# Rotary embedding in a small language-model layer: the sum of the cos and sin products moves from VectorE into TensorE's transposes

## The chip, the core and the metric

The kernel runs on one core of one Trainium2 chip. Such a core has five engines that run their own instruction streams and meet only at semaphores: TensorE (PE, matrix products and transposes), VectorE (DVE), ScalarE (ACT), GpSimd (POOL) and SyncE (SP, which issues transfers). TensorE reads SBUF and writes PSUM, an accumulator memory in banks of 512 float32 per partition. The metric is the time of one execution on the device, in microseconds (us).

## What is computed

The input is 16 rows of 128 tokens. The layer embeds the tokens and normalizes them, adds causal attention with 6 heads of 32 to the stream (width 192; queries, keys and values come from low-rank products), and adds a feed-forward part of hidden width 768 whose weights are masked mixtures. The part that the change concerns is the rotary embedding of queries and keys, ahead of the scores:

```python
def _rot(x):
    h = x.shape[-1] // 2
    return jnp.concatenate([-x[..., h:], x[..., :h]], axis=-1)
cos, sin = _rope_tables(Tt, HD)
q = q * cos + _rot(q) * sin
k = k * cos + _rot(k) * sin
att = jnp.einsum('bhqd,bhkd->bhqk', q, k) / math.sqrt(HD)
```

## The kernel before

Work goes row by row (one row is 128 tokens, a token to a partition), and every engine runs the same software pipeline: a step t handles a different stage for each of several rows. In step t the queries, keys and values of row t are made, scores, softmax and the transposes of the probabilities belong to row t-1, the product with the values to row t-2, the output product to row t-3, the second layer norm to row t-4; the embedding and its two norms run up to four rows ahead. Steps -4 to 4 are written out, steps 5 to 11 are one hardware loop of seven trips (`Fori`), and steps 12 to 19 are written out again. The early steps also compute the mixed weights of the feed-forward part (on POOL, ACT and DVE beside the rows), the late ones begin its hidden layer; after them the feed-forward part runs to the end, mostly on TensorE.

The order on each engine is the order in which `step(t)` writes it; nothing is reordered by a planner. What matters here, with the names that the rows below use:

- TensorE in a step: the qkv products of row t into `ps_qkv` (line 796, which waits until ACT has copied the `qkT` and `x1T` of the step before), mask and scores of row t-1 into `ps_s` (829, 833), the output product (846), probabilities times values into `ps_pv` (858), then transposes alone: `qk` of row t (867, four of 96 columns of `qk` each), the normed row t+1 (876, three), `o` of row t-2 (890, two, which wait for DVE), the second norm's row (901, three) and the probabilities `p` of row t-1 (910, six, which wait for ACT's exponentials).
- DVE in a step: the three normalizations (574), statistics, the low parts (580), then the rotary embedding of row t, the maxima of the scores `nmax` (649), reciprocal and scaling of `o` (657, 661, which wait for line 858), the residual sum (668) and two statistics.
- ACT in a step: high parts (440), the values `vaug` (472, after the rotary products), the six exponentials (445, after `nmax`), and the copies out of PSUM in the order `x1T` (490), `qkT` (497), `pT` (504), `oT`, `x2T`.
- POOL in a step: scale and shift of a row (287, 289), three inverse deviations (353, 355), the embedding sum (276, 279, 282); in the early steps also the gathers of token rows (328) and the low parts of weights (388, 392).

The rotary embedding itself is four DVE instructions. Lines 633, 635 and 637 read `ps_qkv` and write `cos_part` (queries and keys times the cos table, 128 x 384) and the two halves of `sin_part`; line 642 adds the two into `qk`. The semaphores are `rope_parts` (three counts for a row), `qk_done` (the sum is there) and `qkT_ps` (the transposes are done).

## Time and profile before

| what | value |
|---|---|
| median of 3 runs | 237.37 us (236.05 to 237.65) |
| the profiled execution | 234.96 us, its span 233.1 us |
| PE busy in the span | 195.8 us (84%) |
| DVE busy | 169.8 us (73%) |
| ACT, POOL busy | 107.3 us (46%), 110.1 us (47%) |
| mean granted TensorE clock | 0.963 of full speed |

Times in rows are microseconds from the start of the span. PE is TensorE's matrix work, PEld its weight loads, which overlap it. A row of the timeline is one instruction, or several alike that follow one another (`x4`): start, length, engine, line, what it wrote and read, and in brackets the idle time of the engine just before it with what ended it. Matmuls are pipelined, so the length of a group contains the latency of its last member; the distance from one group's start to the next one's is what the group costs the engine.

### The profile page before, as it was taken

How to read it: one execution, taken by the hardware profiler on the slowest of the kernel's cores; microseconds unless marked ns; L12 is line 12 of the kernel's file. 1: busy time of each engine (PE TensorE's matmuls, PEld its weight loads, DVE VectorE, ACT ScalarE, POOL GpSimd, SP SyncE). 2: the span in 40 equal slices, each digit the busy share in tenths (PEclk: the TensorE clock that was granted, in tenths of full speed). 3: DMA queues.
4: the chain of work that ended last, by engine and by line, in shares of the span. 5: the costliest groups of instructions: out<-in, count | busy, mean ns of one | idle time of the engine just before them, and what ended most of it. 6: DMA issues, size and time to landing. Idle time of an engine off the chain costs nothing. (4 is left out here: it accounts for less than half of the span.)

```text
span 233.1 us, 4473 instructions
## 1 busy us (share of the span) xinstructions
PE 195.8 (84%) x1300; PEld 166.6 (71%) x1300; DVE 169.8 (73%) x429; ACT 107.3 (46%) x284; POOL 110.1 (47%) x204
## 2 busy tenths in 40 slices
PE   0698696799797988998899989989576999999875
PEld 0675575578696967786777778767454998898774
DVE  0788679977978888988899887643489748576563
ACT  2354146367284477447645765563534423232200
POOL 3846799989897765586555530011195000000000
PEclk9999999959987999999999999999979999999999
DMA  6590010100100000000000000000000001002021
GB/s 164 119 327 17 18 34 1 38 17 17 37 0 1 0 0 0 0 0 0 0 0 3 0 1 3 0 0 4 0 0 0 3 0 67 0 0 67 0 87 51
DMA packets 4991, 6.28 MB, mean 27 GB/s; under 512 B 761, under 2 KB 4153, under 8 KB 4978
## 3 DMA queue, kind: packets, MB, share of 16 engines
q1 hardware_dynamic: 3794, 3.90, 5.4%
q0 software_dynamic: 768, 1.57, 2.6%
q10 hardware_dynamic: 416, 0.64, 1.1%
q8 instruction: 7, 0.11, 0.2%
q14 instruction: 6, 0.05, 0.1%
HBM read 4.54 MB, written 1.57 MB: 26 GB/s over the span
## 5 line engine op out<-in xcount | busy, mean ns | idle before, releaser
L445 ACT ACTIVATE p<-ps_s,nmax 128x128 f32<-128x128 f32 x96 | 26.6, 376 | 23.2 <-DVE nmax L649 23.2
L353 POOL TENSOR_TENSOR ve<-mv,eps_sb 128x1 f32<-128x1 f32 x48 | 11.1, 232 | 51.8 <-DVE mv L569 51.6
L355 POOL TENSOR_TENSOR rstd<-ve,half_neg 128x1 f32<-128x1 f32 x48 | 28.1, 586 | 3.8
L796 PE MATMUL ps_qkv<-wqkv_hi,x1T 128*128 128x288 f32 x96 | 21.8, 341 | 4.5 <-ACT qkT L497 4.4
L921 PE MATMUL ps_s<-w_parts,hT_hi 128*128 128x384 f32 x72 | 22.0, 359 | 2.3 <-DVE hT_lo L706 1.3
L858 PEld LDWEIGHTS ps_pv<-vaug,pT 128*128 128x128 f32 x192 | 23.5, 192 | 0.1
L858 PE MATMUL ps_pv<-vaug,pT 128*128 128x33 f32 (+1 forms) x192 | 22.9, 270 | 0.0
L580 DVE TENSOR_TENSOR x_parts<-x,x_parts 128x192 fp32r<-128x192 f32 x32 | 15.0, 496 | 9.7 <-ACT x_parts L440 9.7
L574 DVE TENSOR_SCALAR x<-H,mv,rstd 128x192 f32<-128x192 f32 (+1 forms) x32 | 14.6, 458 | 10.2 <-POOL rstd L355 10.2
L796 PEld LDWEIGHTS ps_qkv<-wqkv_hi,x1T 128*128 128x128 f32 x96 | 16.4, 217 | 7.4 <-ACT x1T L490 6.1
L704 DVE CAST hT_hi<-h_act 128x512 fp32r<-128x512 f32 x24 | 11.8, 491 | 12.7 <-PE ps_pv L923 12.7
L524 ACT ACTIVATE h_act<-ps_qkv,b 128x512 f32<-128x512 f32 x16 | 10.9, 689 | 18.0 <-DVE hT_lo L706 13.2
L328 POOL DMA_INDIRECT H<-in_tok_table,ids_seg_sb x16 | 16.1, 1007 | 6.3 <-issue 3.6
L472 ACT COPY vaug<-ps_qkv 128x192 f32<-128x192 f32 (+1 forms) x16 | 5.1, 320 | 30.2 <-DVE sin_part L637 30.2
L706 DVE TENSOR_TENSOR hT_lo<-h_act,hT_hi 128x512 fp32r<-128x512 f32 x24 | 18.1, 756 | 0.8
L923 PE MATMUL ps_s<-w_parts,hT_lo 128*128 128x192 f32 x72 | 18.1, 251 | 0.0
L567 DVE BATCH_NORM_STATS2 bn<-H 128x6 f32<-128x192 f32 (+1 forms) x48 | 17.0, 353 | 0.9
L910 PE MATMUL ps_s<-ident,p 128*128 128x128 f32 x96 | 15.7, 303 | 1.1 <-ACT p L445 1.1
L867 PE MATMUL ps_qkv<-ident,qk 128*96 128x128 f32 x64 | 10.9, 298 | 6.7 <-DVE qk L642 6.7
L796 PE MATMUL ps_qkv<-x2T,w_hi 128*128 128x512 f32 (+1 forms) x48 | 14.5, 410 | 1.8 <-ACT h_act L524 1.8
L921 PEld LDWEIGHTS ps_s<-w_parts,hT_hi 128*128 128x128 f32 x72 | 13.5, 188 | 3.5 <-DVE hT_lo L706 2.8
L846 PE MATMUL ps_ow<-wo_sb,oT 96*128 96x192 f32 x64 | 14.6, 351 | 1.1 <-ACT x2T L516 1.1
(126 smaller groups left out, 491.6 us busy)
## 6 DMA issues: line engine op xcount, KB each, us to landing
w<-in_w_fc SPq DMA_DIRECT2D x1, 1152.0 KB, 5.5
out<-H SPq DMA_DIRECT2D x3, 384.0 KB, 2.6
w<-in_w_proj SPq DMA_DIRECT2D x1, 576.0 KB, 7.0
rows_sb<-in_rows_in SPq DMA_DIRECT2D x1, 480.0 KB, 5.9
out<-H SPq DMA_DIRECT2D x4, 96.0 KB, 1.6
proj_sb<-in_qkv_low_rank ACTq DMA_DIRECT2D x1, 324.0 KB, 5.2
H<-in_tok_table,ids_seg_sb POOLq DMA_INDIRECT x16, 2.8
pos_rope_sb<-in_pos_rope ACTq DMA_DIRECT2D x1, 160.0 KB, 2.4
```

Source lines behind the costliest of these rows:

```text
L328: pool.indirect_dma_start(out=row(H, b), out_offset=None, in_=tok_table, in_offset=bass.IndirectOffsetOnAxis(ap=ids_sb[:, b:b + 1], axis=0))\
L355: pool.tensor_tensor(rstd[k][:, :], ve[k][:, :], half_neg[:, :], ALU.pow)\
L445: e = act.activation(p[:, h * T:(h + 1) * T], s_bank[h // 2][:, (h % 2) * T:(h % 2 + 1) * T], ACT.Exp, bias=nmax[:, h:h + 1])
L567: dve.bn_stats(bn[k][:, :], x).then_inc(bn_done[k], 1)
L574: dve.tensor_scalar(dst, x, mv[k][:, 0:1], rstd[k][:, 0:1], ALU.subtract, ALU.mult)\
L580: return dve.tensor_tensor(dst[:, D:2 * D].bitcast(f32r), x[:, :], dst[:, 0:D], ALU.subtract)
L706: dve.tensor_tensor(hT["lo"][:, w], x, hT["hi"][:, w].bitcast(fp32), ALU.subtract)\
L796: mm = pe.matmul(dst, lhsT(k, rows, part), rhs(k, rows, part), start=(i == 0), stop=(i == len(PARTS) - 1))
L858: mm = pe.matmul(ps_pv[:, h * VW:(h + 1) * VW], pT[:, s * T:(s + 1) * T], vaug[:, bass.ds(b * (HEADS * VW) + h * VW, VW)], start=True, sto ...
L910: mm = pe.transpose(s_bank[h // 2][:, (h % 2) * T:(h % 2 + 1) * T], p[:, h * T:(h + 1) * T], ident[:, :])
L921: pe.matmul(ps_y[r][:, 0:2 * D], hT["hi"][:, w], w1_parts[:, 2 * m * D:(2 * m + 2) * D], start=(m == 0), stop=(m == HC - 1), skip_group_ch ...
L923: mm = pe.matmul(ps_y[r][:, 0:D], hT["lo"][:, w], w1_parts[:, 2 * m * D:(2 * m + 1) * D], start=False, stop=(m == HC - 1), skip_group_chec ...
```

## The change

The DVE instruction of line 642, its tensor `qk` and its semaphore `qk_done` go. TensorE transposes `cos_part` and `sin_part` instead of `qk`: for each of the four column groups, the transpose of the cos part begins a sum in PSUM (`start=True`) and the transpose of the sin part is added to it (`stop=True`). So a step has eight transposes there instead of four, they wait for `rope_parts` and not for `qk_done`, and DVE's `cos_part` of the next row waits until the transposes of this one are done (`qkT_ps`).

```diff
-        qk = sb("qk", [T, 2 * D])
-        qk_done = sem("qk_done")
...
                     if later(t, 0):
-                        dve.wait_ge(qk_done, b)
+                        dve.wait_ge(qkT_ps, b)
                     dve.tensor_tensor(heads(cos_part), heads(qkv), table(cos_sb, whole), ALU.mult)\
                        .then_inc(rope_parts, 1)
...
-                    dve.wait_ge(rope_parts, 3 * b + 3)
-                    if later(t, 0):
-                        dve.wait_ge(qkT_ps, b)
-                    dve.tensor_tensor(qk[:, :], cos_part[:, :], sin_part[:, :], ALU.add).then_inc(qk_done, 1)
...
-                    pe.wait_ge(qk_done, b + 1)
+                    pe.wait_ge(rope_parts, 3 * b + 3)
                     for c in range(4):
-                        mm = pe.transpose(ps_qk[0:KH, c * T:(c + 1) * T], qk[:, c * KH:(c + 1) * KH], ident[:, :])
+                        dst, part = ps_qk[0:KH, c * T:(c + 1) * T], slice(c * KH, (c + 1) * KH)
+                        pe.matmul(dst, cos_part[:, part], ident[:, :], start=True, stop=False, is_transpose=True)
+                        mm = pe.matmul(dst, sin_part[:, part], ident[:, :], start=False, stop=True,
+                                       is_transpose=True)
                     mm.then_inc(qkT_ps, 1)
```

DVE in the loop, from the cos product to the reciprocal, before (an ISA row sets up a wait or an address):

```order
L633 TENSOR_TENSOR cos_part<-ps_qkv,pos_rope_sb 128x384 [waits qk_done,qkv_ps]
L635 TENSOR_TENSOR sin_part<-ps_qkv,pos_rope_sb 128x12x16
L637 TENSOR_TENSOR sin_part<-ps_qkv,pos_rope_sb 128x12x16
L639 ISA
L642 TENSOR_TENSOR qk<-cos_part,sin_part 128x384 [waits qkT_ps,rope_parts]
L648 ISA [waits s_ps]
L649 TENSOR_REDUCE nmax<-ps_s 128x6 [waits p_done]
L657 RECIPROCAL rsum<-ps_pv 128x6 [waits pv_ps]
```

and after:

```order
L631 TENSOR_TENSOR cos_part<-ps_qkv,pos_rope_sb 128x384 [waits qkT_ps,qkv_ps]
L633 TENSOR_TENSOR sin_part<-ps_qkv,pos_rope_sb 128x12x16
L635 TENSOR_TENSOR sin_part<-ps_qkv,pos_rope_sb 128x12x16
L642 ISA [waits s_ps]
L643 TENSOR_REDUCE nmax<-ps_s 128x6 [waits p_done]
L651 RECIPROCAL rsum<-ps_pv 128x6 [waits pv_ps]
```

The maxima now follow the sin products directly, and the wait for the transposes has moved up to the cos product.

TensorE in the same loop, from the last product with the values to the transposes of `o`, before:

```order
L858 MATMUL ps_pv<-vaug,pT 128x33
L867 MATMUL ps_qkv<-ident,qk 96x128 [waits qk_done]
L867 MATMUL ps_qkv<-ident,qk 96x128 x3
L872 REGISTER_ALU
L876 MATMUL ps_qkv<-ident,x_parts 128x128 [waits v_done,x1_done]
L876 MATMUL ps_qkv<-ident,x_parts 128x128 x2
L890 MATMUL ps_pv<-ident,o 96x128 [waits o_done]
```

and after:

```order
L862 MATMUL ps_qkv<-ident,cos_part 96x128 [waits rope_parts]
L863 MATMUL ps_qkv<-ident,sin_part 96x128
L862 MATMUL ps_qkv<-ident,cos_part 96x128
L863 MATMUL ps_qkv<-ident,sin_part 96x128
L862 MATMUL ps_qkv<-ident,cos_part 96x128
L863 MATMUL ps_qkv<-ident,sin_part 96x128
L862 MATMUL ps_qkv<-ident,cos_part 96x128
L863 MATMUL ps_qkv<-ident,sin_part 96x128
L869 REGISTER_ALU
L873 MATMUL ps_qkv<-ident,x_parts 128x128 [waits v_done,x1_done]
L873 MATMUL ps_qkv<-ident,x_parts 128x128 x2
L887 MATMUL ps_pv<-ident,o 96x128 [waits o_done]
```

Four transposes more stand ahead of those of `x_parts` and `o`; nothing else on TensorE has moved.

## Rows read from the trace of the kernel before

**Rows 1.** Busy time by stretch: stretch, length, engines' busy us (instructions), granted clock, transfers.

```profile
45.00:54.90 9.90, 9.48 (x57) 7.82 (x57) 7.31 (x17) 5.86 (x18) 8.84 (x16) 0.66 0.07 20
...
96.00:104.00 8.00, 7.19 (x62) 6.03 (x61) 6.81 (x20) 4.66 (x14) 5.10 (x12) 1.00 0.00 0
...
181.00:221.00 40.00, 39.63 (x225) 35.79 (x223) 25.99 (x56) 12.39 (x18) 0.00 (x0) 1.00 0.06 20
```

**Rows 2.** Timeline of DVE, one trip of the loop, rotary part to rotary part.

```profile
94.23 0.54 DVE L633 TENSOR_TENSOR cos_part<-ps_qkv,pos_rope_sb 128x384 f32<-128x384 f32 x1
...
94.96 0.34 DVE L637 TENSOR_TENSOR sin_part<-ps_qkv,pos_rope_sb 128x192 f32<-128x192 f32 x1
95.34 0.93 DVE L642 TENSOR_TENSOR qk<-cos_part,sin_part 128x384 f32<-128x384 f32 x1
96.19 0.94 DVE L649 TENSOR_REDUCE nmax<-ps_s 128x6 f32<-128x768 f32 x1
97.06 0.18 DVE L657 RECIPROCAL rsum<-ps_pv 128x6 f32<-128x6 f32 x1
...
102.12 0.54 DVE L633 TENSOR_TENSOR cos_part<-ps_qkv,pos_rope_sb 128x384 f32<-128x384 f32 x1
```

**Rows 3.** Timeline of PE, the same trip, and the first product after the loop.

```profile
91.99 0.64 PE L796 MATMUL ps_qkv<-wqkv_hi,x1T 128*128 128x288 f32 x3 [0.48 <-ACT qkT L497]
...
95.24 1.43 PE L858 MATMUL ps_pv<-vaug,pT 128*128 x12
96.50 0.62 PE L867 MATMUL ps_qkv<-ident,qk 128*96 128x128 f32 x4
96.95 0.49 PE L876 MATMUL ps_qkv<-ident,x_parts 128*128 128x128 f32 x3
97.78 0.42 PE L890 MATMUL ps_pv<-ident,o 128*96 128x128 f32 x2 [0.33 <-DVE o L661]
...
98.48 0.92 PE L910 MATMUL ps_s<-ident,p 128*128 128x128 f32 x6
...
123.56 0.64 PE L796 MATMUL ps_qkv<-wqkv_hi,x1T 128*128 128x288 f32 x3 [0.48 <-ACT qkT L497]
```

**Rows 4.** Timeline of ACT, the same trip.

```profile
97.25 1.66 ACT L445 ACTIVATE p<-ps_s,nmax 128x128 f32<-128x128 f32 x6 [1.50 <-DVE nmax L649]
98.77 0.52 ACT L490 CAST x1T<-ps_qkv 128x384 fp32r<-128x384 f32 x1
```

**Rows 5.** Groups by line in the loop (84.1 to 123.5): count, busy us, mean ns.

```profile
L867 PE MATMUL ps_qkv<-ident,qk 128*96 128x128 f32 x20 | 3.1, 277 | 0.0
```

**Rows 6.** Timeline of all engines in the steps before the loop.

```profile
28.15 1.09 PE L867 MATMUL ps_qkv<-ident,qk 128*96 128x128 f32 x4 [2.12 <-DVE qk L642]
...
28.66 0.43 POOL L353 TENSOR_TENSOR ve<-mv,eps_sb 128x1 f32<-128x1 f32 x1 [0.98 <-DVE mv L569]
...
29.03 0.85 PE L876 MATMUL ps_qkv<-ident,x_parts 128*128 128x128 f32 x3
...
42.58 1.95 POOL L388 TENSOR_TENSOR w_lo<-w,w_hi 128x384 fp32r<-128x384 f32 x2
42.76 2.19 DVE L642 TENSOR_TENSOR qk<-cos_part,sin_part 128x384 f32<-128x384 f32 x1
...
44.48 0.92 POOL L287 TENSOR_TENSOR H<-H,rows_sb 128x192 f32<-128x192 f32 x1
...
45.01 0.64 PE L867 MATMUL ps_qkv<-ident,qk 128*96 128x128 f32 x4 [1.29 <-DVE qk L642]
...
49.97 0.43 DVE L574 TENSOR_SCALAR x<-H,mv,rstd 128x192 f32<-128x192 f32 x1 [1.37 <-POOL rstd L355]
```

**Rows 7.** Timeline after the loop: three starts on PE, and POOL's line 287 in the loop.

```profile
92.47 0.60 POOL L287 TENSOR_TENSOR H<-H,rows_sb 128x192 f32 x1
...
139.03 0.64 PE L796 MATMUL ps_qkv<-wqkv_hi,x1T 128*128 128x288 f32 x3 [0.48 <-ACT qkT L497]
...
146.27 0.64 PE L796 MATMUL ps_qkv<-wqkv_hi,x1T 128*128 128x288 f32 x3 [0.37 <-ACT qkT L497]
...
151.62 0.42 PE L890 MATMUL ps_pv<-ident,o 128*96 128x128 f32 x2 [0.23 <-DVE o L661]
```

## The prediction, written before the changed kernel ran

> **What bounds the kernel now.** I read the busy time by stretch first [rows 1]. From 181 to 221 us TensorE is busy 39.63 of 40 us; this is the feed-forward part, which the change doesn't touch, so all that it can win or lose lies before about 155 us. In the loop (96 to 104) TensorE is busy 7.19 of 8.00 us and DVE 6.81, and the granted clock is full: two engines are close to full, and the sum of busy time can't say which sets the pace. So next comes the timeline of one trip, engine by engine.
>
> DVE [rows 2]: from one cos product to the next it takes 102.12 - 94.23 = 7.89 us. The add runs from 95.34 to 96.27, the maxima start at 96.19: the reader is to see that `nmax` starts when DVE is free of the add, and not when the scores are there. ACT [rows 4] confirms it: it had been idle for 1.50 us when the exponentials began, released by `nmax`. TensorE [rows 3]: four trips lie between the products at 91.99 and 123.56, again 7.89 us each, and TensorE stands still twice in a trip, 0.33 us for `o` from DVE and 0.48 us for ACT's copy of `qkT`. ACT reaches that copy only behind the exponentials, and these wait for `nmax`. So DVE's instruction stream sets the pace of the loop, the add is in it, and TensorE has a little air.
>
> Before the loop it is otherwise: in 45 to 54.9 POOL is busy 8.84 of 9.90 us [rows 1], and DVE waits 1.37 us for one of POOL's deviations [rows 6]. There POOL sets the pace.
>
> **What the change removes.** In a trip the add holds DVE from 95.34 to 96.19, 0.85 us to the next start [rows 2]. The gap ahead of it goes too: the second sin product starts at 94.96 and ends at 95.30, and since `nmax` began 0.08 us before the add had ended, I let it begin 0.08 us before the sin product ends, at 95.22. That is 0.97 us earlier; DVE alone would need 6.92 us for a trip.
>
> **What it adds.** Four transposes on TensorE. The four of line 867 start at 96.50 and the next group at 96.95 [rows 3]: 0.45 us for four, 0.11 each, though one alone lasts 0.277 us [rows 5]. I take 0.45 us for the four new ones. An accumulating transpose does not occur in this trace. The low end is nothing at all, if they would fit in TensorE's idle time of 0.81 us in a trip; the high end is the whole length of 0.277 us for each, 1.11 us. I take 0.45 because these are transposes of the same shape.
>
> What stands behind them on TensorE is everything else of the trip. Without any wait, TensorE needs 4.96 us from the first product to the transposes of `x_parts` (91.99 to 96.95), 0.33 for these (three at 0.11), 0.70 for the transposes of `o` and of the second norm (97.78 to 98.48), and 0.77 for the six of `p` (0.92 less one length of 0.28 over five is 0.13 each) [rows 3, 5]: 6.76 us. With 0.45 it is **7.21**.
>
> The wait that moves: DVE's cos product now waits for the transposes of the row before. In a trip these end at about 97.6 (96.50 + 0.62 + 0.45), and the next cos product is due at 101 or later: nothing waits. TensorE's own wait for `rope_parts` is no later than its wait for the sum was.
>
> **What is late next.** With DVE a microsecond ahead, its reciprocal runs into the products with the values, which end 4.68 us after the first product of the trip (96.67 - 91.99) [rows 3]. From there the circle closes over two trips: reciprocal to the next cos product 5.06 us, cos product to `nmax` 0.99 (1.96 less 0.97) [rows 2], `nmax` to exponentials 1.06, exponentials to the copy of `x1T` 1.52 (97.25 to 98.77), that copy to the next first product 1.11 (98.77 to 91.99 + 7.89) [rows 2 to 4]. The sum is 14.42 us for two trips, **7.21** for one. A third path, the longer transposes up to the copy of `x1T`, gives 5.90 + 1.11 = 7.01 us. Three limits so close together won't be met exactly; I choose **7.35**, and keep 6.92 (DVE alone) and 7.54 as ends. The latter is TensorE's present busy time, 7.89 less the 0.81 it stands still, plus 0.45. Of 0.97 us removed, a trip keeps 0.54. Six of the seven trips count so: **-3.2 us** (ends -5.8 and -2.1). The first trip I count with the steps before it.
>
> **Steps before the loop.** There are six adds, at most 2.19 us long, where POOL's work on the weights runs beside [rows 6]. Little of that comes back, since POOL has no wait to lose: near 50 us DVE would only wait longer than 1.37 us. What POOL does gain: at 28.66 it had waited 0.98 us for DVE's statistics behind an add; I take 0.8 of that, somewhat less than the 0.85 that an add holds DVE in the loop. And where its line 287 met the add it took 0.92 us [rows 6] instead of 0.60 in the loop [rows 7], 0.32 more; the row stands for three such meetings, and with a smaller one of line 276 they give about 1.1. Near 28 us TensorE's transposes take 0.22 each, twice the time (28.15 to 29.03 for four), so four more cost what the earlier start returns. I take **-1.9 us**; the ends are -0.8 (the first gain alone) and -3.5 (DVE's steps return half of their adds).
>
> **Steps after the loop.** From 139.03 to 146.27 a step takes 7.24 us [rows 7], which is TensorE's limit already; there the gain is about nothing. The two steps from 123.56 [rows 3] to 139.03 take 15.47; I give them 0.4. In the last step with transposes TensorE stood idle 0.23 us ahead of line 890 at 151.62; the 0.45 us in front of it lack 0.2 of cover. Together **-0.2 us**, ends +0.5 and -1.0.
>
> The sum is -5.3 us. Against the profiled execution, 234.96, this is 229.7. That execution was 2.4 us faster than the median of the three runs shown, so I put the same difference on the median: 237.37 - 5.3, about **232.0 us**.
>
> **Rivals.**
>
> *The pairs don't pipeline.* The sin transpose adds to the columns that the cos transpose has just written. If it waits for that one's end, the four cost 1.11 us and TensorE's trip is 6.76 + 1.11 = 7.87: the loop stays at 7.89, three steps after it lose 0.6 each, and the early 1.9 remain: about 237.3, no change. For it: no accumulating transpose in the trace. Against it: the products of line 796 accumulate five deep, three of 288 columns in 0.64 us [rows 3], with no sign of such a wait. It decides from 1.13 us for the four, where TensorE alone reaches 7.89. Chance 0.11.
>
> *The clock falls.* Transposes replace nothing on TensorE; they lengthen a stretch, from 96.50 to the end of the trip, that holds nothing else. If the granted clock fell in it to the level of 1.2 GHz, the transposes would take 0.22 us each, as at 28.15 [rows 6]: 22 in a trip, 0.11 more each, 2.4 us, and a trip would go to 9.6, slower by 1.7: seven trips make +12, less 1.9, about 247 us. It decides from 0.54 us in a trip, that is from a quarter of the transposes. For it: the clock was down to 0.66 in 45 to 54.9 [rows 1], just after TensorE had waited 1.29 us at the transposes [rows 6]. Against it: that was a wait, and the change takes that wait's cause away; in the loop 18 transposes in a trip, with 0.33 us of waiting among them, run at a clock of 1.00. Chance 0.06. The Trainium skill, "TensorE: Matmul & The Clock Gate", Part 4 (PE-mode transpose), speaks for this rival: it says that work in transpose mode isn't counted as activity in the way products are, so that the full clock doesn't engage for it. By that rule the loop's clock should have suffered already; the granted 1.00 in 96 to 104 [rows 1] disagrees, and I side with the row.
>
> *DVE keeps the pace.* The new transposes vanish in TensorE's idle time and a trip takes 6.92: -5.8 instead of -3.2, about 229.4. Against it: the reciprocal's wait above. Chance 0.06.
>
> **Chances and range.** My forecast has 0.77. The kernel is faster by over 1% (2.4 us, about what a measurement of it can tell from no change) in the forecast and where DVE keeps the pace, 0.83; within 1% where the pairs don't pipeline, 0.11; slower where the clock falls, 0.06. With the bounds of the terms the forecast goes from -2.4 (2.1 + 0.8 - 0.5) to -10.3; all the good ends at once are unlikely, so I stop at -8.4: 229.0 to 235.0, and 0.6 more above for a part of the pairs' case: 229.0 to 235.6.
>
> **What would show it.** On TensorE, eight transposes in about 0.9 us from start to the next group's start. In the loop, first products 7.35 us apart, TensorE's waits of 0.33 and 0.48 us shorter, and a new wait of DVE's reciprocal for the products with the values. Before the loop, POOL without the 0.98 us and line 287 at 0.60. I am wrong if a trip stays at 7.6 or more, if the granted clock in the loop is below 1.00, or if the early steps gain more than 3.5 us, since then POOL did not set their pace.

## The result, and the profile after

The changed kernel took **228.09 us** (median of 4 runs, 227.57 to 229.56) against 236.78 us of the kernel before in the same session (4 runs): ratio 0.964, 95% interval [0.958, 0.970]. Its profiled execution took 228.3 us, with a span of 226.5 us at a mean granted clock of 0.97. It is faster, as forecast, but 0.9 us below the low end of the range. Here and below a ratio leaves out executions over 1.5% above the fastest of their kernel, which concerns three of the changed kernel in a second set of six.

The table sets the two traces side by side. A step begins with its first product of the qkv projection (`ps_qkv<-wqkv_hi,x1T` on TensorE); step 0 begins at 23.26 us before and at 23.89 after.

| Stretch | before | after | change | forecast |
|---|---|---|---|---|
| span's start to step 0 | 23.26 | 23.89 | +0.63 | 0 |
| step 0 to step 6 (before the loop, with its first trip) | 52.90 | 49.84 | -3.06 | -1.9 |
| step 6 to step 12 (six trips) | 47.40 | 44.04 | -3.36 | -3.2 |
| step 12 to step 15 | 22.71 | 21.91 | -0.80 | -0.2, with the last step |
| step 15 to the end | 86.83 | 86.82 | -0.01 | |
| span | 233.1 | 226.5 | -6.6 | -5.3 |

How much of this one more execution of each kernel repeats (an exact copy of the kernel before, a second profile of the changed one): steps 0 to 6 took 52.57 and 50.33 us there, so the 3.06 is 2.2 to 3.1; step 15 began at 146.28 and 139.37 us, against 146.27 and 139.68. The gain of 6.6 to 6.9 us ahead of step 15 repeats; the later start doesn't (23.60 and 23.39).

**The loop.** DVE in one trip of the changed kernel, in the columns of [rows 2] (start, duration, engine, line, operation, and in brackets the idle time ahead and who ended it):

```profile
98.37 0.54 DVE L631 TENSOR_TENSOR cos_part<-ps_qkv,pos_rope_sb 128x384 f32<-128x384 f32 x1
...
99.11 0.34 DVE L635 TENSOR_TENSOR sin_part<-ps_qkv,pos_rope_sb 128x192 f32<-128x192 f32 x1
99.37 0.94 DVE L643 TENSOR_REDUCE nmax<-ps_s 128x6 f32<-128x768 f32 x1
100.23 0.18 DVE L651 RECIPROCAL rsum<-ps_pv 128x6 f32<-128x6 f32 x1
100.65 0.36 DVE L655 TENSOR_TENSOR o<-ps_pv,rsum 128x192 f32<-128x192 f32 x1 [0.24 <-DVE rsum L651]
...
105.55 0.55 DVE L631 TENSOR_TENSOR cos_part<-ps_qkv,pos_rope_sb 128x384 f32<-128x384 f32 x1
```

The maxima now start 1.00 us behind the cos product, where it was 1.96: the 0.97 us forecast as removed are removed to 0.01. ACT's wait for them fell with it, from 1.50 us [rows 4] to 0.53:

```profile
100.42 1.66 ACT L443 ACTIVATE p<-ps_s,nmax 128x128 f32<-128x128 f32 x6 [0.53 <-DVE nmax L643]
```

TensorE in the same trip, to be read beside [rows 3]:

```profile
95.50 0.63 PE L790 MATMUL ps_qkv<-wqkv_hi,x1T 128*128 128x288 f32 x3
...
98.74 1.42 PE L852 MATMUL ps_pv<-vaug,pT 128*128 x12
100.00 0.29 PE L862 MATMUL ps_qkv<-ident,cos_part 128*96 128x128 f32 x1
100.12 0.27 PE L863 MATMUL ps_qkv<-ident,sin_part 128*96 128x128 f32 x1
100.23 0.27 PE L862 MATMUL ps_qkv<-ident,cos_part 128*96 128x128 f32 x1
...
100.78 0.27 PE L863 MATMUL ps_qkv<-ident,sin_part 128*96 128x128 f32 x1
100.89 0.49 PE L873 MATMUL ps_qkv<-ident,x_parts 128*128 128x128 f32 x3
101.22 0.38 PE L887 MATMUL ps_pv<-ident,o 128*96 128x128 f32 x2
...
103.06 0.64 PE L790 MATMUL ps_qkv<-wqkv_hi,x1T 128*128 128x288 f32 x3 [0.46 <-ACT qkT L495]
```

Two things are to be seen. A transpose that adds to the columns just written starts 0.11 us behind the one that wrote them (100.00, 100.12, 100.23), as separate transposes did: the eight hold TensorE from 100.00 to 100.89. And the wait for `o` is gone, while the 0.48 us wait for ACT's copy of `qkT` is left only in every second trip, at 0.34 to 0.46 us: the six trips take 7.18, 7.42, 7.17, 7.56, 7.18 and 7.53 us, two and two 14.60, 14.73 and 14.71. The new wait of the reciprocal for the value products is there, in the other of two trips, and closes the circle of the prediction:

```profile
107.76 0.20 DVE L651 RECIPROCAL rsum<-ps_pv 128x6 f32<-128x6 f32 x1 [0.27 <-PE ps_pv L852]
108.20 0.36 DVE L655 TENSOR_TENSOR o<-ps_pv,rsum 128x192 f32<-128x192 f32 x1 [0.24 <-DVE rsum L651]
...
113.09 0.54 DVE L631 TENSOR_TENSOR cos_part<-ps_qkv,pos_rope_sb 128x384 f32<-128x384 f32 x1
```

**The stretches of [rows 1]**, by the same windows (stretch, length, busy us of PE, PEld, DVE, ACT and POOL with their instructions, granted clock, transfers):

```profile
45.00:54.90 9.90, 8.36 (x69) 6.88 (x67) 8.33 (x25) 6.36 (x18) 8.77 (x16) 1.00 0.08 22
96.00:104.00 8.00, 7.54 (x69) 6.87 (x68) 6.36 (x21) 5.40 (x17) 6.03 (x13) 1.00 0.00 0
```

In the loop DVE is down from 6.81 to 6.36 us of 8, TensorE up from 7.19 to 7.54, and the clock is full. (The last of [rows 1], 181 to 221, no longer lies at the same work, since everything stands 6.6 us earlier; the step table's 86.82 us answers to it.)

**Before the loop.** The clock of 0.66 in 45 to 54.9 is gone there, but it did not vanish; it moved. In 63.1 to 72.3 TensorE waited 2.23 us for a sin product, and its transposes then start 0.21 us apart at 0.42 us each:

```profile
63.10:72.30 9.20, 6.97 (x52) 6.37 (x53) 6.62 (x19) 4.11 (x14) 8.12 (x17) 0.84 0.00 1
```
```profile
69.94 0.45 PE L862 MATMUL ps_qkv<-ident,cos_part 128*96 128x128 f32 x1 [2.23 <-DVE sin_part L635]
70.18 0.42 PE L863 MATMUL ps_qkv<-ident,sin_part 128*96 128x128 f32 x1
70.39 0.42 PE L862 MATMUL ps_qkv<-ident,cos_part 128*96 128x128 f32 x1
```

The clock is not what made these steps shorter: its mean from step 0 to step 6 rose from 0.88 to 0.97 (rows below), but two of the experiments' kernels that keep the add there took 52.91 us at 0.95 (change after the loop alone) and 53.02 at 0.97 (transposes of `qk` twice).

POOL is the busiest engine of these steps, now as before, and DVE waits for it as in the last of [rows 6], by the same 1.37 us:

```profile
43.69 0.61 POOL L285 TENSOR_TENSOR H<-H,rows_sb 128x192 f32<-128x192 f32 x1
...
48.75 0.43 DVE L572 TENSOR_SCALAR x<-H,mv,rstd 128x192 f32<-128x192 f32 x1 [1.37 <-POOL rstd L353]
```

The prediction looked for the gain on POOL. Busy time from step 0 to step 6, and POOL's groups there (count, busy us, mean ns, idle us ahead). The kernel before:

```profile
23.26:76.16 52.90, 44.03 (x288) 37.44 (x288) 43.20 (x107) 26.75 (x80) 46.33 (x78) 0.88 0.07 18
```
```profile
L287 POOL TENSOR_TENSOR H<-H,rows_sb 128x192 f32<-128x192 f32 (+1 forms) x6 | 4.7, 782 | 0.1
L353 POOL TENSOR_TENSOR ve<-mv,eps_sb 128x1 f32<-128x1 f32 x15 | 4.1, 273 | 1.6 <-DVE mv L569 1.6
...
L276 POOL TENSOR_TENSOR seg_add<-seg_diff,seg_f 128x192 f32<-128x192 f32 x6 | 3.5, 587 | 0.0
```

And the same lines of the changed kernel, where they are 285, 351 and 274:

```profile
23.89:73.73 49.84, 43.03 (x312) 36.83 (x312) 36.33 (x100) 26.73 (x80) 44.37 (x77) 0.97 0.07 19
```
```profile
L285 POOL TENSOR_TENSOR H<-H,rows_sb 128x192 f32<-128x192 f32 (+1 forms) x6 | 3.6, 599 | 0.1
L351 POOL TENSOR_TENSOR ve<-mv,eps_sb 128x1 f32<-128x1 f32 x15 | 3.3, 221 | 0.7 <-DVE mv L567 0.7
L274 POOL TENSOR_TENSOR seg_add<-seg_diff,seg_f 128x192 f32<-128x192 f32 x6 | 3.2, 532 | 0.0
```

POOL's busy time fell by 46.33 - 44.37 = 1.96 us, and what is left of the stretch, its idle time, from 6.57 to 5.47, by 1.10; of this 0.9 is its wait for DVE's statistics (1.6 to 0.7). Of the busy part, line 287 gives 1.1 (4.7 to 3.6), line 353 0.8 and line 276 0.3.

This is bookkeeping, and no cause yet: busy and idle time of any engine add up to the stretch. The copy of the kernel before and the second profile of the changed one repeat line 287 (784 and 614 ns) and line 353 (295 and 250), but not line 276 (528 and 504), and POOL waited 0.7 us for the statistics in both. Whether POOL's shorter lines make the steps shorter is tested below, by the add that reads PSUM.

**After the loop.** The step of 7.24 us [rows 7] takes 7.02, without a wait at its end where 0.37 us stood before:

```profile
132.66 0.63 PE L790 MATMUL ps_qkv<-wqkv_hi,x1T 128*128 128x288 f32 x3 [0.48 <-ACT qkT L495]
...
139.68 0.63 PE L790 MATMUL ps_qkv<-wqkv_hi,x1T 128*128 128x288 f32 x3
```

### The profile page after: what moved, and what is told of

Same layout as the page of the kernel before. It is cut to its first block, busy times and chain, and to the rows that moved or that the text cites. A ratio compares the mean times of both kernels' runs of the same rounds, so it can differ in the third digit from the quotient of the medians.

```text
span 226.5 us, 4570 instructions
## 1 busy us (share of the span) xinstructions
PE 197.5 (87%) x1364; PEld 172.5 (76%) x1364; DVE 155.8 (69%) x413; ACT 108.5 (48%) x284; POOL 108.7 (48%) x204
## 4 chain that ended last, share of the span: by engine, by line
PE 33%; DVE 9%; ACT 5%; issue 3%; POOL 1%; DVEq 0%; ACTq 0%; POOLq 0%
PE ps_qkv L790 9%; PE ps_s L918 6%; PE ps_x L790 3%; PE ps_pv L852 3%; PE ps_s L920 3%; PE ps_pv L918 2%; PE ps_ow L840 2%; DVE hT_lo L700 1%; ACT p L443 1%; DVE x_parts L578 1%; PE ps_s L827 1%; DVE hT_hi L698 1%; DVE x L572 1%; PE ps_pv L920 1%; POOL rstd L353 1%
## 5 line engine op out<-in xcount | busy, mean ns | idle before, releaser
L351 POOL TENSOR_TENSOR ve<-mv,eps_sb 128x1 f32<-128x1 f32 x48 | 10.6, 221 | 46.2 <-DVE mv L567 46.0
L353 POOL TENSOR_TENSOR rstd<-ve,half_neg 128x1 f32<-128x1 f32 x48 | 28.6, 596 | 3.8
L790 PE MATMUL ps_qkv<-wqkv_hi,x1T 128*128 128x288 f32 x96 | 20.7, 328 | 3.5 <-ACT qkT L495 3.1
L578 DVE TENSOR_TENSOR x_parts<-x,x_parts 128x192 fp32r<-128x192 f32 x32 | 14.7, 487 | 10.6 <-ACT x_parts L438 10.5
L862 PE MATMUL ps_qkv<-ident,cos_part 128*96 128x128 f32 x64 | 16.7, 297 | 4.3 <-DVE sin_part L635 4.2
L790 PEld LDWEIGHTS ps_qkv<-wqkv_hi,x1T 128*128 128x128 f32 x96 | 15.5, 205 | 6.5 <-ACT x1T L488 3.9
L863 PE MATMUL ps_qkv<-ident,sin_part 128*96 128x128 f32 x64 | 16.4, 291 | 0.0
L790 PE MATMUL ps_qkv<-x2T,w_hi 128*128 128x512 f32 (+1 forms) x48 | 15.6, 436 | 0.4 <-ACT h_act L522 0.4
L840 PE MATMUL ps_ow<-wo_sb,oT 96*128 96x192 f32 x64 | 14.6, 351 | 1.1 <-ACT x2T L514 1.1
```

The source lines that it names most:

```text
L353: pool.tensor_tensor(rstd[k][:, :], ve[k][:, :], half_neg[:, :], ALU.pow)\
L578: return dve.tensor_tensor(dst[:, D:2 * D].bitcast(f32r), x[:, :], dst[:, 0:D], ALU.subtract)
L790: mm = pe.matmul(dst, lhsT(k, rows, part), rhs(k, rows, part), start=(i == 0), stop=(i == len(PARTS) - 1))
L840: mm = pe.matmul(ps_ow[:, 0:D], oT[:, c * T:(c + 1) * T], wo_sb[:, c * D:(c + 1) * D], start=(c == 0), stop=(c == 1))
L862: pe.matmul(dst, cos_part[:, part], ident[:, :], start=True, stop=False, is_transpose=True)
```

## The experiments

There are twelve runs, in three sets. Where a time is given it is a median, with the kernel before beside it on the same chip; trips and steps are from the traces.

### The change in one part of the program at a time

The order of the steps in the program is the same in all of them; a function of the step's number says where TensorE makes the sum. Where it doesn't, the kernel before stands.

```diff
+        def summed_by_pe(t):
+            return not isinstance(t, int)                      # in the loop alone
+            return isinstance(t, int) and t < STEADY[0]        # or: before the loop alone
+            return isinstance(t, int) and t >= STEADY[1]       # or: after the loop alone
...
-                    dve.tensor_tensor(qk[:, :], cos_part[:, :], sin_part[:, :], ALU.add).then_inc(qk_done, 1)
+                    if not summed_by_pe(t):
+                        ...
+                        dve.tensor_tensor(qk[:, :], cos_part[:, :], sin_part[:, :], ALU.add).then_inc(qk_done, 1)
```

> The unchanged kernel before, once more, to see how its executions scatter. Theory A (the profiled execution of before, 234.96 us, was a fast one by chance, and the size of the gain is best read stage by stage): ratio 1.000 within 0.3%, executions between 235 and 238 us, with granted clocks that do not go with the time. Rival B (its usual executions lose 2 us more to a lower clock than the profiled one did): the slower executions have the lower clocks, 0.95 and below against 0.963.

Measured: 236.19 us (12 runs, 234.89 to 238.23) beside 236.15 (29 runs), ratio 1.000 [0.997, 1.004]. Its profiled execution took 234.89 us, 0.07 less than that of [rows 1 to 7], while its median lies 1.3 higher: so much one execution can lie off, by itself. Theory A: the six executions above 236.5 us have mean clocks of 0.957 to 0.971, those below it 0.962 to 0.971, so the slower ones are not those of the lower clock, as rival B would have it.

> The change in the seven trips of the loop alone; the steps before and after it keep the add. Theory A: a trip goes from 7.89 to about 7.34 us as in the changed kernel, so -3.4 us or a little more with the first trip, ratio 0.984 to 0.987. Rival C (the loop only profits because the steps before hand it rows earlier): the trips fall back to 7.6 or more and less than 2 us are gained.

Measured: 231.64 us, ratio 0.982 [0.977, 0.986], so -4.5 us. Steps 6 to 12 took 43.39 us, 7.23 a trip, and the first trip (step 5 to 6) 8.80 instead of 9.56 (9.38 in the copy). Rival C is refuted. A trip is even 0.11 us shorter than in the changed kernel, though the loop's program is the same:

```profile
95.52 0.20 DVE L662 RECIPROCAL rsum<-ps_pv 128x6 f32<-128x6 f32 x1 [0.34 <-PE ps_pv L863]
95.83 0.36 DVE L666 TENSOR_TENSOR o<-ps_pv,rsum 128x192 f32<-128x192 f32 x1
...
100.59 0.54 DVE L637 TENSOR_TENSOR cos_part<-ps_qkv,pos_rope_sb 128x384 f32<-128x384 f32 x1
```

Here the product for `o` follows the reciprocal by 0.31 us and not by 0.44 as above (107.76 to 108.20), the next cos product follows it by 5.07 and not by 5.33, and two trips take 14.46 us. That is the circle of the prediction with its own length (5.06 and 14.42). Why DVE's piece is shorter here, no run shows.

> The change in the steps before the loop alone (rows 0 to 4). Theory A: the first product of the loop's second trip comes about 3.1 us earlier in the trace, and the time falls by as much, ratio 0.986 to 0.988. Theory of the prediction: 1.9 us, 0.992. Rival B (the clock of TensorE is what the early waits cost, more in the usual executions than in the profiled one): 4 to 5 us, 0.980, and a higher clock than before.

Measured: 233.23 us, 0.989 [0.986, 0.993], -2.9 us, theory A's number. Steps 0 to 6 took 50.54 us instead of 52.90, and a trip of the loop 7.90.

> The change in the steps after the loop alone (rows 12 to 15). Theory A, from the two traces: 0.8 us, ratio 0.996 to 0.998. The prediction had 0.2. Rival: nothing, because these steps are set by TensorE, which gets 0.45 us more in each.

Measured: 236.05 us, 0.999 [0.996, 1.003], which shows no gain. Its trace does: steps 12 to 15 took 21.90 us, 0.81 less, as in the changed kernel. The rest of that execution was longer (88.73 us from step 15 to the end, 86.83 before), so the 0.8 us drowned; the clock fell in it to the level of 1.2 GHz where that of before stayed full (row further below).

The three parts add up to 7.5 us by their medians (4.5, 2.9 and 0.1). By the traces, from step 0 to step 15, they gain 4.33, 2.37 and 0.54 us on the 123.01 of [rows 1 to 7], together 7.24; the changed kernel gains 7.22. The parts are independent as far as this can tell.

### Which half of the change costs, and which gains

> The changed kernel with four transposes only: cos_part is transposed and sin_part is left out, so this leaves the sin terms out of queries and keys. It takes the four added transposes off TensorE and keeps the rest. Theory A (a circle over two trips, from the products with the values over DVE's reciprocal and ACT's exponentials back to the first product, holds the trip, as TensorE's own work nearly does): the trip stays at 7.2 to 7.3 us, and the whole time is 1 to 2 us below the changed kernel, ratio to before 0.957 to 0.960. Rival D (TensorE's instruction stream is the limit now): the trip falls by 0.4 us, to about 6.9, DVE's own need, and the time by 4 us or more, ratio 0.948.

Against the changed kernel:

```diff
-                        pe.matmul(dst, cos_part[:, part], ident[:, :], start=True, stop=False, is_transpose=True)
-                        mm = pe.matmul(dst, sin_part[:, part], ident[:, :], start=False, stop=True,
-                                       is_transpose=True)
+                        mm = pe.transpose(dst, cos_part[:, part], ident[:, :])
```

Measured: 228.22 us beside 235.73 (23 runs), 0.967 [0.962, 0.972]; span 226.2, a trip 7.29. The trip is theory A's, the time is neither's. In the loop the four added transposes cost nothing: six trips take 43.74 us without them, and 44.04 and 43.73 in two executions of the changed kernel. After it they cost 0.6 us, though the medians hide it: without them steps 12 to 15 took 21.30 us (21.91 and 21.92 with them), and steps 0 to 6 took 49.57 (49.84 and 50.33), which is within the scatter of those; what came behind step 15 took 88.36 us, against 86.82 and 89.63.

> The kernel before with its add, and with each of the four transposes of qk issued twice: TensorE's part of the change alone. Theory A: in the loop the 0.45 us go into TensorE's waits of 0.33 and 0.48 us, and the trip stays at 7.89 within 0.1; the steps after the loop lose 0.2 to 0.4 each, the early ones at half the clock up to 0.9; together +0.5 to +2 us, ratio 1.002 to 1.008. Rival (transposes on top of DVE's pace cost their full length): 16 times 0.45, +7 us, 1.03.

```diff
-                        mm = pe.transpose(ps_qk[0:KH, c * T:(c + 1) * T], qk[:, c * KH:(c + 1) * KH], ident[:, :])
+                        for _ in range(2):
+                            mm = pe.transpose(ps_qk[0:KH, c * T:(c + 1) * T], qk[:, c * KH:(c + 1) * KH],
+                                              ident[:, :])
```

Measured: 236.33 us, 1.002 [0.998, 1.005], a trip 7.91. Beside the add the four transposes cost next to nothing (0.2 to 0.5 us from step 0 to step 15): in the loop they fit into the 0.81 us a trip that TensorE stands still [rows 3]. The rival's +7 us is refuted.

> The kernel before with its add, but with the sin products written to free columns of PSUM, so that the add has one operand in SBUF and one in PSUM, in two halves of 192 (and the sin products in four pieces). ACT's copy of the values waits for the add. Theory E (half of the add's cost was that it and GpSimd kept each other waiting while both used SBUF, and an add that reads PSUM is not held up): the two halves take 0.35 us each at every place, none of 0.9 or 2.2, and POOL's line 287 is back at 0.60 where it took 0.92. DVE's trip: 0.85 for the add becomes about 0.55, but two sin pieces more cost 0.3; so the loop stays near 7.9, and the early steps gain 1 to 2 us: ratio 0.992 to 0.996. Rival: the add's length there comes from something else (a wait for the semaphore, the engine's clock), the pieces are as long as the add was, and nothing is gained or 1% lost.

```diff
+        sin_part = [ps_qkv[:, 0:D], ps_qkv[:, 2 * PB - D:2 * PB]]
...
-                    dve.tensor_tensor(qk[:, :], cos_part[:, :], sin_part[:, :], ALU.add).then_inc(qk_done, 1)
+                    for w in range(2):
+                        part = slice(w * D, (w + 1) * D)
+                        mm = dve.tensor_tensor(qk[:, part], sin_part[w], cos_part[:, part], ALU.add)
+                    mm.then_inc(qk_done, 1)
```

Measured: 235.17 us, 0.998 [0.994, 1.002]; steps 0 to 6 took 52.52 us, a trip 7.82. DVE near the add that took 2.19 us in [rows 6], and two groups of the whole run by count, busy us and mean ns:

```profile
41.73 2.46 DVE L580 TENSOR_TENSOR x_parts<-x,x_parts 128x192 fp32r<-128x192 f32 x1 [1.26 <-ACT x_parts L440]
...
45.35 0.62 DVE L648 TENSOR_TENSOR qk<-ps_qkv,cos_part 128x192 f32<-128x192 f32 x2
```
```profile
L648 DVE TENSOR_TENSOR qk<-ps_qkv,cos_part 128x192 f32<-128x192 f32 x32 | 9.9, 352 | 0.5
L580 DVE TENSOR_TENSOR x_parts<-x,x_parts 128x192 fp32r<-128x192 f32 x32 | 17.8, 584 | 11.7 <-ACT x_parts L440 11.7
```

The reader is to see two things. Once an operand of the add is in PSUM, no add is slow: all 32 halves take about 0.35 us, also beside POOL's work, where the whole add took from 0.56 to 2.19 us. But POOL's work still meets DVE, now one operation away: the 2.46 us went to the subtraction for `x_parts`, whose operands both lie in SBUF and which takes 0.36 us in the median. It can meet it without this edit too: 2.37 us at 40.97 in the second profile of the changed kernel, 0.36 at 41.11 in the first. This agrees with the Trainium skill, "SBUF — State Buffer", section on the two separate sides: of an operation of VectorE with two inputs in SBUF and one of GpSimd that reads SBUF, the first to start keeps the other out for its whole length. So the delay is the meeting's and not the add's, and a kernel that only makes the add immune gains 0.4 us before the loop, where one that takes the add off DVE gains 3.06.

The same kernel tests POOL as the cause of that gain. Its POOL from step 0 to step 6:

```profile
23.19:75.71 52.52, 43.20 (x289) 35.61 (x288) 42.66 (x124) 26.53 (x80) 44.83 (x78) 0.90 0.07 18
```
```profile
L287 POOL TENSOR_TENSOR H<-H,rows_sb 128x192 f32<-128x192 f32 (+1 forms) x6 | 3.8, 636 | 0.0
L353 POOL TENSOR_TENSOR ve<-mv,eps_sb 128x1 f32<-128x1 f32 x15 | 3.8, 255 | 2.8 <-DVE mv L569 2.8
```

Line 287 is nearly as short as in the changed kernel, and POOL's busy time with 44.83 us nearly as small (44.37 there, 46.33 before). Yet the steps took 52.52 us: what POOL saved in work it spent in waiting for DVE's statistics, 2.8 us. So POOL's shorter lines alone don't shorten these steps. What this kernel lacks beside the changed one is DVE's shorter stream (42.66 us busy, 36.33 there), which lets POOL start sooner (0.7 us of that wait). That this is the cause is the likeliest reading; no kernel here shortens DVE's stream and leaves POOL's lines long.

### What sets the trip of 7.34 us

> The changed kernel with the products with the values issued ahead of the output product on TensorE (lines 852 before 840), which ends them about 0.8 us earlier in a step. Theory A: this opens the circle at its first link, the reciprocal no longer waits, and the trip goes from 7.34 to TensorE's own 7.2 or a little below: -1 to -2 us on the changed kernel, ratio to before 0.955 to 0.960. Rival D (TensorE's stream is the limit): no change, 0.964.

The edit moves the block of `is_row(t, LAG_OW)` (the output product, `ps_ow`) behind those of `is_row(t, LAG_PV)` (the value products, `ps_pv`) in TensorE's step:

```diff
-                if is_row(t, LAG_OW):
-                    ...                                        # ps_ow
                 if is_row(t, LAG_PV):
                     ...                                        # ps_pv
+                if is_row(t, LAG_OW):
+                    ...                                        # ps_ow
```

Measured: 228.5 us, 0.967 [0.962, 0.971], like the changed kernel; but the alternation is gone: five trips of the loop take 35.81 us, 7.16 each. TensorE stands still in none of them:

```profile
89.03 0.63 PE L790 MATMUL ps_qkv<-wqkv_hi,x1T 128*128 128x288 f32 x3
...
91.52 1.53 PE L840 MATMUL ps_pv<-vaug,pT 128*128 x12
92.88 0.90 PE L853 MATMUL ps_ow<-wo_sb,oT 96*128 96x192 f32 x4
93.61 0.27 PE L862 MATMUL ps_qkv<-ident,cos_part 128*96 128x128 f32 x1
...
96.19 0.63 PE L790 MATMUL ps_qkv<-wqkv_hi,x1T 128*128 128x288 f32 x3
```

The trip is theory A's, the time rival D's: the first two trips took 11.45 and 7.94 us (10.69 and 7.18 in the changed kernel), so that by step 12 nothing is gained (94.23 us from step 0, 93.88 there). The 7.16 us look like TensorE's own need, which the prediction had at 7.21. But DVE had no wait for another engine but 0.20 us for POOL in these trips either, so its own need could be 7.16 too. The last set was made to part the two.

> The changed kernel itself once more, beside many runs of the kernel before. Theory A (the base of the prediction's sum was too high: the median of the first three runs of the kernel before, 237.37 us, lay over what it gives in the long run, 236.15 us over 29 runs): ratio 0.966 to 0.969, time about 228.2 us beside 236.0 us, so that the whole gain is about 7.9 us. Theory B (the first pair of times was right): before 236.8 us, gain 8.7 us, ratio 0.964. By the spans of the traces alone (233.1 to 226.5 us) it would be 6.6 us.

Measured: 230.75 us (median of 6 runs, 227.34 to 234.14) beside 235.75 (11 runs), 0.971 [0.964, 0.978]. The kernel before lies where theory A has it; for the changed kernel neither number came, and the interval holds both theories' ratios. Its trace is the changed kernel's up to step 15 (begun at 139.37 us, 139.68 in the first), with a trip of 7.29 us; what it is longer, 89.63 us instead of 86.82, lies behind it, in the feed-forward part for the most. The same five microseconds of work, of this run:

```profile
217.00:222.00 5.00, 4.32 (x16) 4.32 (x17) 1.57 (x4) 0.00 (x0) 0.00 (x0) 0.50 0.31 98
```

of the kernel with the change after the loop alone:

```profile
223.97:228.97 5.00, 4.32 (x19) 4.32 (x20) 1.78 (x5) 0.00 (x0) 0.00 (x0) 0.66 0.30 98
```

and of the first profile of the changed kernel:

```profile
217.31:222.31 5.00, 4.33 (x30) 4.33 (x31) 2.35 (x6) 0.00 (x0) 0.00 (x0) 1.00 0.36 118
```

A clock of 0.50 (the 1.2 GHz level) and 16 products against 30 (19 at a mean of 0.66 in the second row), right after a wait of TensorE for `hT_lo` of 1.28 us. The same wait of 1.27 or 1.28 us stands in all fourteen traces; behind it the clock fell in these two and stayed full in the other twelve. So whether the clock falls there differs from run to run. With this and with falls at other places behind step 15 the time from there to the end goes from 86.38 to 89.63 us over the fourteen traces, and the first profiles of both kernels happen to agree in it (86.83 and 86.82).

> The changed kernel, with VectorE's residual add put between the reciprocal and the product that waits for it, so that the 0.24 us wait on the reciprocal is filled. Theory A (the circle over two trips that runs through VectorE's reciprocal sets the loop's trip, 7.34 us): the trip falls by up to 0.12 us, towards the 7.16 us that TensorE needs by itself, 0.7 us in the loop, about 227.5 us in all. Theory B (the trip is set by the x1T path or by TensorE's order, not by VectorE's piece): loop trip 7.34 us as in the changed kernel, 228.2 us. Against: the product itself comes 0.1 us later, and with it TensorE's transposes of it.

```diff
                     dve.reciprocal(rsum[:, :].unsqueeze(2), pv3[:, :, HD:VW]).then_inc(rsum_done, 1)
+                if is_row(t, LAG_OW):
+                    b = t - LAG_OW
+                    dve.wait_ge(ow_ps, b + 1)
+                    dve.tensor_tensor(row(H, b), row(H, b), ps_ow[:, 0:D], ALU.add).then_inc(h1_done, 1)
+                if is_row(t, LAG_PV):
+                    b = t - LAG_PV
                     dve.wait_ge(rsum_done, b + 1)
```

Measured: 228.67 us, 0.969 [0.963, 0.974], span 225.1. Six trips took 43.16 us, 7.19 each; behind the first two, two trips take 14.30 us:

```profile
92.43 0.20 DVE L651 RECIPROCAL rsum<-ps_pv 128x6 f32<-128x6 f32 x1 [0.26 <-PE ps_pv L858]
92.77 0.35 DVE L656 TENSOR_TENSOR H<-H,ps_ow 128x192 f32 x1
93.04 0.35 DVE L663 TENSOR_TENSOR o<-ps_pv,rsum 128x192 f32<-128x192 f32 x1
```

The 0.24 us wait is filled, and two trips take 14.30 us. From a reciprocal that had waited for the value products to the next cos product there are 4.91 us here, 5.07 in the kernel with the change in the loop alone, 5.19 and 5.33 in the two profiles of the changed kernel; two trips take 14.30, 14.46, 14.57 to 14.59 and 14.60 to 14.73. The circle over two trips goes through this piece of DVE, once in two trips. Theory A.

> The changed kernel with both moves: the value products ahead of the output product on TensorE, and VectorE's residual add between the reciprocal and the product that waits for it. Theory A (with the value products first, TensorE works back to back and its own need of 7.16 us is the trip): 7.16 us again, time about 228.2 us, as with the first move alone. Theory B (VectorE's own need, 7.16 us by its rows there, is the limit): 0.24 us less, 6.9 us a trip, 1.4 us less over six trips, about 227 us.

Measured: 229.24 us, 0.971 [0.965, 0.976]. A trip is 7.16 us again (35.80 for five), and DVE, which needs 0.24 us less, waits for TensorE instead:

```profile
93.28 0.35 DVE L656 TENSOR_TENSOR H<-H,ps_ow 128x192 f32 x1 [0.53 <-PE ps_ow L859]
```

Theory A: the floor of 7.16 us is TensorE's, and not DVE's.

> As the kernel with both moves, but without the four transposes of the sin products, which are left out of the sum. TensorE then needs about 6.72 us a trip. Theory A (TensorE's own work is the limit of the kernel with both moves): the trip falls from 7.16 us to where VectorE stops it, 6.92 us by the prediction's rows, 1.4 us less over six trips, about 226.8 us. Theory B (VectorE's own need is the limit): 7.1 to 7.2 us a trip still, same time as the kernel with both moves.

Measured: 225.02 us, 0.953 [0.949, 0.957]; six trips took 42.53 us, 7.09 each. The floor gave way, but by 0.07 us, not by the 0.24 of theory A: TensorE now waits up to 0.2 us for `qkT`, DVE up to 0.5 for `ps_ow`, and the trips alternate again (7.15 and 7.02). The trip is theory B's, but not by its reason, since DVE waits; a circle over both engines may be the next limit, which was not followed further. Of the 4.2 us by which the time fell against the kernel with both moves, the traces give 2.1 up to step 15 (0.5 in steps 0 to 6, 0.9 in six trips, 0.7 in steps 12 to 15), and 1.7 behind it (86.38 us here, 88.04 there), where the clock fell less.

None of the versions with a move is shown to be faster than the changed kernel: 228.5, 228.67 and 229.24 us lie among its own two medians.

## Why the prediction was right in the loop and wrong around it

The predicted 232.0 us missed 228.09 by 3.9 us. By the prediction's own sum these are: 2.4 from its last step, the transfer from the profiled execution to the median; 1.2 from the steps before the loop; 0.6 from those after it; 0.2 from the loop; 0.2 by which the changed kernel's profile lay above its median; and, the other way, 0.6 for a later start that nothing in the change explains.

**The base (an offset carried over without a reason, 2.4 us).** "That execution was 2.4 us faster than the median of the three runs shown, so I put the same difference on the median." The difference was no property of the kernel. Over 29, 23 and 11 later runs the kernel before had medians of 236.15, 235.73 and 235.75 us, not 237.37; a profile of an exact copy, 234.89 us, stood beside a median of 236.19. So the three runs lay some 1.2 us too high and the profile some 1.2 us too low, and the sum of both was carried over to a kernel whose first profile lay 0.2 us above its median. Put as a ratio, the forecast was 232.0 / 237.37 = 0.977, and the two sets of runs gave 0.964 [0.958, 0.970] and 0.971 [0.964, 0.978]. How large this part of the miss is, so few runs can't say: the changed kernel's profile of 228.3 lay 0.2 us above its first median and 2.45 below its second, 230.75, which lies inside the range. What the traces repeat is the miss in the steps, 1.3 to 1.6 us.

**Before the loop (wrong, -1.9 for -3.06).** "Little of that comes back, since POOL has no wait to lose": this step failed. POOL does wait for DVE, and with its lines shortened but DVE's stream left long the steps took 52.52 us, POOL waiting 2.8 us; with DVE's stream 6.3 us shorter as well they took 49.84. Read most simply, DVE's stream and POOL's pace these steps together, and the gain can't be added up on POOL's lines, as the sum did; how the two share it stays open. That the sum's entries look right is in part luck. It had 0.8 for the one wait on the statistics (measured 0.9, but the copy of the kernel before waited no longer than the changed one) and 1.1 for lines 287 and 276 (measured 1.1 and 0.3). What it left out is line 353, the shortest of POOL's instructions: 15 of them, 52 ns less each, 0.8 us. [Rows 6] had shown one such at 0.43 us, and it was read for its wait alone. Of DVE's 6.9 us less busy time (43.20 to 36.33) 3.06 came back.

**The loop (mechanism right, 7.34 for 7.35, the last tenth by luck).** The removed 0.97, the pairs at 0.11 us apart, the clock at 1.00, the new wait at the reciprocal and the circle over two trips all came as said. TensorE's own need was put at 7.21 and is 7.16 (value products first). The circle was put at 14.42 us for two trips and is 14.6 to 14.7: from the reciprocal at 107.76 to the next cos product at 113.09 there are 5.33 us where 5.06 stood in the sum, 0.14 of them because the product for `o` now follows 0.44 us behind the reciprocal and not 0.30 (97.06 to 97.36). The forecast took 7.35 as a margin over its limits because three lay close together; what holds the trip above 7.21 is the longer piece of DVE in the circle, which no term foresaw. With the piece at 5.07 us, in the kernel with the change in the loop alone, the trip was 7.23: the circle's own sum was the better forecast, and the margin hit by luck.

**After the loop (wrong, -0.2 for -0.80).** "From 139.03 to 146.27 a step takes 7.24 us [rows 7], which is TensorE's limit already": these rows themselves speak against it, since 0.48 and 0.37 us of waiting for `qkT` end those steps. A limit with a wait in it is none; without waits the step is 7.02 us, four transposes included, and the transposes are felt there: without them the same step took 6.63. The kernel with the change after the loop alone shows the same 0.81.

**The rivals.** *The pairs don't pipeline*: refuted by the rows at 100.00 to 100.89. *The clock falls*: in the loop it did not, with 22 transposes a trip at 1.00. The Trainium skill ("TensorE: Matmul & The Clock Gate", Part 4) says that the full clock doesn't engage for transposes; read as the prediction read it, the clock would have fallen here, and this trace disagrees, as that of before did. A stretch of transposes without products no run here shows. Where the clock did fall, at 69.94 us and near 162 in the first profile and at 217 in the second, TensorE had stood waiting (2.23, 2.01 and 1.28 us). *DVE keeps the pace*: its 229.4 us is near the time measured, but its mechanism is refuted by the trip of 7.34; it would have been right for the wrong reason.

**Why the four transposes cost nothing in the loop.** Two trips take 14.6 us without them too (7.28 and 7.32, 7.25 and 7.33). The circle sets the pace, and it runs through the value products, DVE and ACT, not through the rotary transposes; they fill time in which TensorE waits. Where the circle is cut (value products first) they are in the floor of 7.16 us, and leaving them out gives 0.07 us a trip; after the loop they cost 0.6 us in three steps.

## What to carry to other kernels

A limit read off a stretch that still has waits in it is no limit: subtract the waits first, then add what the change adds. Work that two engines fight over has a price on both: when it is removed from one, go through every line of the other that ran beside it, the shortest and most frequent too, and ask whether that engine will then finish sooner or only wait longer for the first. And carry no offset between one profiled execution and a small median to another kernel; forecast the difference of the traces, and give the base its own share of the range.

## What the runs showed of the hardware

An fp32 add of 128x384 from two operands in SBUF took 0.56 us at its shortest and 2.19 beside GpSimd's work; split into two with one operand in PSUM, each half took 0.35 us at all 32 places. Transposes accumulate in PSUM at the pitch of separate ones, 0.11 us here. The granted clock fell to the level of 1.2 GHz behind a wait of TensorE of 1.28 us in two traces and stayed full behind the same wait in twelve others; what tells them apart these runs don't show.
